# Attention of the second half on half sums and half differences of the features

**Profiler page.** One profiled execution on the slowest core, in us unless ns is written; L12 is line 12 of the kernel. 1 busy time (PEld: TensorE's weight loads), 2 busy tenths in 40 slices (PEclk: granted clock), 3 DMA queues, 4 the chain that ended last, 5 costly groups with the idle time before them and its releaser, 6 DMA issues.

```text
span 591.0 us, 8389 instructions; the slowest of 8 cores (588.6 to 591.0 us)
## 1 busy us (share of the span) xinstructions
PE 573.6 (97%) x2772; PEld 262.3 (44%) x2772; DVE 303.1 (51%) x451; ACT 179.3 (30%) x249; POOL 261.8 (44%) x423
## 2 busy tenths in 40 slices
PE   8889999999999999999999999999999999999994
PEld 3444444444444444444444444444444444444442
DVE  3886623364533331111332446988889887313222
ACT  3557841133312341222323223323333223001011
POOL 2677761166403341000002549999899990001010
PEclk9999999999999999999999999999999999999998
DMA  8982039464626456900105751553345500010101
GB/s 217 330 168 48 1 55 154 79 108 70 91 54 106 73 93 109 151 5 1 71 37 108 132 118 39 103 107 73 73 78 99 106 4 1 7 65 37 71 37 72
DMA packets 14202, 49.51 MB, mean 84 GB/s; under 512 B 1744, under 2 KB 3152, under 8 KB 13392
## 3 DMA queue, kind: packets, MB, share of 16 engines
q0 software_dynamic: 8544, 31.46, 32.4%
q1 hardware_dynamic: 5328, 17.45, 8.5%
q10 hardware_dynamic: 288, 0.07, 0.1%
HBM read 72.04 MB, written 8.39 MB: 136 GB/s over the span
## 4 chain that ended last, share of the span: by engine, by line
PE 87%; DMA 4%; DVE 3%; issue 3%; POOL 2%; ACT 1%; DVEq 0%; POOLq 0%; ACTq 0%; SPq 0%
PE pb L465 13%; PE pa L465 13%; PE pc L639 11%; PE pa L639 11%; PE pa L732 7%; PE pb L639 7%; PE pc L732 7%; PE pb L732 7%; PE pc L341 5%; PE psc L732 4%; DMA x<-xin 4%; PE pc L281 1%; PE pt L416 1%; PE pb L341 1%; POOL r L251 1%
## 5 line engine op out<-in xcount | busy, mean ns | idle before, releaser
L465 PE MATMUL pa<-x2t,wgu 128*128 128x512 f16 x384 | 87.6, 379 | 0.8 <-ACT sil L473 0.8
L465 PE MATMUL pb<-x2t,wgu 128*128 128x512 f16 x384 | 87.8, 379 | 0.0
L246 POOL TENSOR_SCALAR r<-mv 128x1 f32<-128x1 f32 x32 | 6.2, 194 | 176.6 <-DVE mv L652 166.0
L639 PE MATMUL pa<-wd,h 128*128 128x512 f16 x276 | 61.5, 379 | 0.0
L639 PE MATMUL pc<-wd,h 128*128 128x512 f16 x276 | 61.5, 379 | 0.0
L465 PEld LDWEIGHTS pa<-x2t,wgu 128*128 128x128 f16 x384 | 37.0, 98 | 44.7 <-issue 1.8
L465 PEld LDWEIGHTS pb<-x2t,wgu 128*128 128x128 f16 x384 | 37.1, 98 | 42.8
L341 PE MATMUL pc<-g,zt 128*128 128x512 bf16 x192 | 44.7, 379 | 0.9 <-ACT g L518 0.9
L478 DVE SCALAR_TENSOR_TENSOR h<-sil,pb 128x512 f16<-128x512 f16 x24 | 16.5, 687 | 54.5 <-PE pb L465 54.5
L660 DVE SCALAR_TENSOR_TENSOR x<-v,gf,x 128x1024 f32<-128x1024 f32 (+1 forms) x17 | 22.5, 1327 | 39.6 <-ACT v L658 39.6
L251 POOL TENSOR_TENSOR r<-r,nhf 128x1 f32<-128x1 f32 x64 | 38.3, 598 | 10.1 <-POOL r L246 0.9
(11 more groups left out here) (162 smaller groups left out, 881.5 us busy)
## 6 DMA issues: line engine op xcount, KB each, us to landing
wgu<-wgu POOLq DMA_DIRECT2D x24, 512.0 KB, 7.1
wp<-wgu POOLq DMA_DIRECT2D x22, 512.0 KB, 8.2
x<-xin SPq DMA_DIRECT2D x16, 512.0 KB, 8.0
out<-x SPq DMA_DIRECT2D x15, 512.0 KB, 2.6
wd<-wdt POOLq DMA_DIRECT2D x6, 1024.0 KB, 13.2
wph<-wgu POOLq DMA_DIRECT2D x2, 512.0 KB, 10.8
out<-x SPq DMA_DIRECT2D x2, 256.0 KB, 2.1
hkf<-hki SPq DMA_DIRECT2D x1, 394.5 KB, 6.6
```

Of the source, the lines that this page charges most:

```text
L246: return P.put("gpsimd", lambda e: e.tensor_scalar(dst, src, s1, s2, op0, op1), *toks)
L465: tok = P.put("tensor", lambda e_, d=d: e_.matmul(ten[:, 512 * half:512 * half + 512], WGU[s][:, 1024 * half + 128 * d:1024 * half + 128 * ...
L639: tok = P.put("tensor", lambda e_, fc=fc, e=e: e_.matmul(pair[:, 512 * fc:512 * fc + 512], (H, HB)[hf][e][:, 128 * tl:128 * tl + 128], WD[ ...
```

**Old kernel.**

- time, median of 3: 593.11 us (592.76 to 595.54)
- the profiled execution: 592.7 us, its span 591.0 us (cores 588.6 to 591.0)
- granted TensorE clock, cores: 0.996 to 0.998
- TensorE busy: 573.6 us, 97% of the span, 2,772 products
- VectorE busy: 303.1 us, 51%, 451 instructions
- ScalarE busy: 179.3 us, 30%, 249 instructions
- GpSimd busy: 261.8 us, 44%, 423 instructions
- chain that ended last: TensorE 87%, DMA 4%, VectorE 3%, issue 3%, GpSimd 2%, ScalarE 1%

**Computes.**

```python
def attn(x):                      # per sequence, x is [T, D] = [2048, 1024]
    bound = irfft(rfft(x) * rfft(bind_key))
    d = sigmoid(decay)
    decay_matrix = where(t >= s, d ** (t - s), 0)
    hologram = decay_matrix @ bound
    return x + gate * irfft(rfft(hologram) * conj(rfft(unbind_key)))

def ffn(x):                       # HIDDEN = 3072, weights int32 / 127
    return (silu(x @ wg.T) * (x @ wu.T)) @ wd.T

x = x + layernorm(attn(layernorm(x)))
x = x + layernorm(ffn(layernorm(x)))
```

**Change tried.** With the strip g as before, `gp` holds half the sum and `gm` half the difference of its two halves of 512 columns. The features of tiles 8 to 15 are folded before the scan: 0 to 511 of `xh` become the sums, 512 to 1023 the differences of the two halves. The carry is folded once, after chunk 1. Four products of `zt` with `gp` and four with `gm` then give two results p and q of 512 columns, and the output's halves are p + q and p - q, formed on VectorE in `v2_op`. The banks of the first half's scan and retrieval are exchanged (PB for PC and back), the strip is copied from PSUM by VectorE (`gc0`) and folded later (`gf0`), and the slots of the remaining work of the second half's tiles move. Tiles 0 to 7 keep sixteen products.

```diff
@@ -127,9 +127,10 @@
     SCA, SIG, LND, S8 = col("sca", 2), col("sig", 1), col("lnd", 1), col("s8", 8)
-    Z, NHF, ONCE = col("z", 1), col("nhf", 1), col("once", 1)
+    S8B = col("s8b", 8)
+    Z, NHF, ONCE, HG = col("z", 1), col("nhf", 1), col("once", 1), col("hg", 1)
     R1, NB1 = col("r1"), col("nb1")
-    SV, SQV, R2, NC2 = col("sv"), col("sqv"), col("r2"), col("nc2")
+    SV, SW, SQV, R2, NC2 = col("sv"), col("sw"), col("sqv"), col("r2"), col("nc2")
     SX, SQX, R3, NB3 = col("sx"), col("sqx"), col("r3"), col("nb3")
@@ -144,6 +145,12 @@
     ZT = [at(f"zt{c}", 4096, BF16, 8192, HOFF[b])[0] for c, b in enumerate((16, 8, 16, 16))]
+    XT = [at(f"xt{i}", 1024, F16, 2048, HOFF[14 + i])[0] for i in range(2)]
+    G32, _ = at("g32", 1024, F32, 4096, WDOFF + 5 * 8192)
+    GP, _ = at("gp", 896, BF16, 1792, WDOFF + 5 * 8192 + 4096)
+    GM, _ = at("gm", 896, BF16, 1792, WDOFF + 5 * 8192 + 4096 + 1792)
+    G2, _ = at("g2", 1024, F32, 4096, WDOFF + 4 * 8192)
     JNK = [at(f"jnk{i}", 1024, BF16, 2048, HOFF[6 + i])[0] for i in range(2)]
@@ -257,13 +264,33 @@
         ch, i = t // 4, t % 4
-        old = scan[0] if ch == 2 else (scan[2] if ch == 3 else None)
         if eng == "scalar":
             xh[t] = P.put("scalar", lambda e: e.activation(
-                XH[ch][i][:], X[t][:], AF.Identity, bias=NB1[:, t:t + 1], scale=R1[:, t:t + 1]), ln1[t], old)
+                XH[ch][i][:], X[t][:], AF.Identity, bias=NB1[:, t:t + 1], scale=R1[:, t:t + 1]), ln1[t])
         else:
             xh[t] = P.put("gpsimd", lambda e: e.tensor_scalar(
-                XH[ch][i][:], X[t][:], R1[:, t:t + 1], NB1[:, t:t + 1], ALU.mult, ALU.add), ln1[t], old)
+                XH[ch][i][:], X[t][:], R1[:, t:t + 1], NB1[:, t:t + 1], ALU.mult, ALU.add), ln1[t])
+    xtmp = {}
+    xf = [None] * TN
+    def xhat2(t, eng="gpsimd"):
+        if eng == "scalar":
+            xtmp[t] = P.put("scalar", lambda e: e.activation(
+                XT[t % 2][:], X[t][:], AF.Identity, bias=NB1[:, t:t + 1], scale=R1[:, t:t + 1]), ln1[t], xtmp.get(t % 2), scan[1])
+        else:
+            xtmp[t] = P.put("gpsimd", lambda e: e.tensor_scalar(
+                XT[t % 2][:], X[t][:], R1[:, t:t + 1], NB1[:, t:t + 1], ALU.mult, ALU.add), ln1[t], xtmp.get(t % 2), scan[1])
+    def xfold(t):
+        ch, i = t // 4, t % 4
+        old = scan[0] if ch == 2 else scan[2]
+        P.put("vector", lambda e: e.tensor_tensor(
+            XH[ch][i][:, 0:512], XT[t % 2][:, 0:512], XT[t % 2][:, 512:1024], ALU.add), xtmp[t], old, sig=False)
+        xh[t] = xtmp[t % 2] = P.put("vector", lambda e: e.tensor_tensor(
+            XH[ch][i][:, 512:1024], XT[t % 2][:, 0:512], XT[t % 2][:, 512:1024], ALU.subtract))
     def xhat_half(half, eng):
@@ -296,6 +323,10 @@
             ZT[ch][:].rearrange("p (d t) -> p d t", d=ND)[:, :, 511:512]), toks)
+        if ch == 1:
+            a = P.put("vector", lambda e: e.tensor_tensor(S8B[:, 0:4], S8[:, 0:4], S8[:, 4:8], ALU.add), s8[1])
+            b = P.put("vector", lambda e: e.tensor_tensor(S8B[:, 4:8], S8[:, 0:4], S8[:, 4:8], ALU.subtract))
+            s8[1] = P.put("vector", lambda e: e.tensor_copy(S8[:], S8B[:]), a, b)
     z0 = {}
@@ -343,6 +374,33 @@
                 z0[a // 4] if t == 0 else zt[ch][a], tk['gr'], tk['g1'], [free[k] for k in keys], sig=(a == ND - 1))
+    def retr2_mm(t):
+        ch, i = t // 4, t % 4
+        for a in range(ND):
+            g, off, lo = (GP, 384 - 128 * a, 0) if a < 4 else (GM, 896 - 128 * a, 512)
+            retr[t] = P.put("tensor", lambda e, a=a, g=g, off=off, lo=lo: e.matmul(
+                PC[:, lo:lo + 512], ZT[ch][:, 512 * a + 128 * i:512 * a + 128 * i + 128],
+                g[:, off:off + 512], start=(a % 4 == 0), stop=(a % 4 == 3)),
+                zt[ch][a], tk["gp"], free["pc"], free["pc1"], sig=(a == ND - 1))
+    def v2_op(t):
+        v, r1 = V[t % 2], R1[:, t:t + 1]
+        p, q = PC[:, 0:512], PC[:, 512:1024]
+        a = [P.put("vector", lambda e, lo=lo: e.scalar_tensor_tensor(
+            v[:, lo:lo + 512], X[t][:, lo:lo + 512], r1, p, ALU.mult, ALU.add), retr[t], ln1[t], x1[t - 2])
+            for lo in (0, 512)]
+        b = P.put("vector", lambda e: e.scalar_tensor_tensor(
+            v[:, 0:512], q, 1.0, v[:, 0:512], ALU.mult, ALU.add, accum_out=SV[:, t:t + 1]), a[0])
+        c = P.put("vector", lambda e: e.scalar_tensor_tensor(
+            v[:, 512:1024], q, -1.0, v[:, 512:1024], ALU.mult, ALU.add, accum_out=SW[:, t:t + 1]), a[1])
+        vv[t] = [b, c]
+        free["pc"] = free["pc1"] = c
+        sv2[t] = P.put("gpsimd", lambda e: e.tensor_tensor(SV[:, t:t + 1], SV[:, t:t + 1], SW[:, t:t + 1], ALU.add), b, c)
+    sv2 = {}
     def v_op(t, pair, keys):
@@ -366,7 +424,7 @@
         c = slice(t, t + 1)
-        a = ts(MA[:, c], SV[:, c], INV_D, NB1[:, c], ALU.mult, ALU.add, vv[t])
+        a = ts(MA[:, c], SV[:, c], INV_D, NB1[:, c], ALU.mult, ALU.add, vv[t], sv2.get(t))
         lna[t] = ts(TA[:, c], MA[:, c], MA[:, c], EPS, ALU.mult, ALU.subtract, a)
@@ -445,7 +503,8 @@
     def load_wd(i):
-        wd_tok.append(P.dma("gpsimd", WD[:, 4096 * i:4096 * i + 4096], wdt[:, 4096 * i:4096 * i + 4096], f"wd{i}"))
+        old = tk["gp"] if i == 4 else (retr[15] if i == 5 else None)
+        wd_tok.append(P.dma("gpsimd", WD[:, 4096 * i:4096 * i + 4096], wdt[:, 4096 * i:4096 * i + 4096], f"wd{i}", old))
     silt = [None, None]
@@ -496,10 +555,10 @@
-    SR = [(PA[:, 0:512], "pa0"), (PA[:, 512:1024], "pa1"), (PS[:], "ps"), (PB[:, 0:512], "pb0"), (PB[:, 512:1024], "pb1")]
-    RP = [(PC, ["pc"]), (PB, ["pb0", "pb1"])]
+    SR = [(PA[:, 0:512], "pa0"), (PA[:, 512:1024], "pa1"), (PS[:], "ps"), (PC[:, 0:512], "pc"), (PC[:, 512:1024], "pc1")]
+    RP = [(PB, ["pb0", "pb1"]), (PC, ["pc", "pc1"])]
     PLAN = """
-    dc0 st0 ln0 hc0 gm0 lm0 xz1:P xz0:A st1 sf0 gm1 gs0 ln1 zf1:A zf0:D gb0 le0 xh1:P st2 gs1 ln2 xh2:A st3
+    dc0 st0 ln0 hc0 gm0 lm0 xz1:P xz0:A st1 sf0 gm1 gs0 ln1 zf1:A zf0:D gb0 le0 xh1:P st2 gs1 ln2 xh2:A st3 gc0
     ra0 ln3 rb0 pw0 xh3:P st4 st5 ln4 sn0 sn2 en0:D sn1 ln5 en2:A st7 sn5 en1:A sn7 xh4:A sn3 xh5:P sn4 en3:D en5:A sn6
@@ -507,8 +566,8 @@
     up1 xo7 mp6 sx6 ga2 ev4:D sx7 lt6 hh0 tr5 up2 ev5:D mp7 xt6 lt7 si1 tr6 cc0 ga3 ev6:D xt7 hh1 si2 tr7
-    ln11 up3 hh2 ev7:A si3 xh11:P ga4 hh3 ln10 up4 si4 ga5 wl4 hh4 ln8 ln9 up5 si5 ga6 wl5 hh5 xh8:P xh9:A up6 si6 ga7
-    wl6 hh6 up7 si7 wl7 hh7 xh10:P
+    ln11 up3 hh2 ev7:A si3 xh11:P ga4 hh3 ln10 up4 gf0 si4 ga5 wl4 hh4 xf11 ln8 ln9 up5 si5 ga6 wl5 hh5 xh8:P
+    xh9:A up6 si6 xf8 xh10:P ga7 wl6 hh6 xf9 up7 si7 wl7 hh7 xf10
     """
@@ -518,14 +577,29 @@
             tk[f"pg{fc}"])
-        if fc == 1:
-            free["pc"] = tk["g1"]
+    def strip_copy():
+        free["pc"] = free["pc1"] = tk["g32"] = P.put("vector", lambda e: e.tensor_copy(G32[:], PC[:]), tk["g0"], tk["g1"])
+    def strip_fold():
+        hg = P.put("gpsimd", lambda e: e.tensor_scalar(HG[:], SCA[:, 1:2], 0.5, None, ALU.mult), ld_sca)
+        a = P.put("vector", lambda e: e.tensor_tensor(G2[:, 0:512], G32[:, 0:512], G32[:, 512:1024], ALU.add), tk["g32"])
+        b = P.put("vector", lambda e: e.tensor_tensor(G2[:, 512:1024], G32[:, 0:512], G32[:, 512:1024], ALU.subtract))
+        a = P.put("scalar", lambda e: e.activation(GP[:, 384:896], G2[:, 0:512], AF.Identity, bias=0.0, scale=HG[:]), hg, a)
+        b = P.put("scalar", lambda e: e.activation(GM[:, 384:896], G2[:, 512:1024], AF.Identity, bias=0.0, scale=HG[:]), b)
+        tk["gp"] = [b, P.put("vector", lambda e: e.tensor_copy(GP[:, 0:384], GP[:, 512:896]), a),
+                    P.put("vector", lambda e: e.tensor_scalar(GM[:, 0:384], GM[:, 512:896], -1.0, None, ALU.mult), b)]
     slots8 = list(itertools.islice(order(), 8))
         "ln": lambda t, g: ln1_small(t),
-        "xh": lambda t, g: xhat(t, g),
+        "xh": lambda t, g: xhat(t, g) if t < 8 else xhat2(t, g),
+        "xf": lambda t, g: xfold(t),
+        "gc": lambda t, g: strip_copy(),
+        "gf": lambda t, g: strip_fold(),
         "xz": lambda t, g: xhat_half(t, g),
@@ -577,20 +651,17 @@
     SB = [(PC[:, 0:512], "pc"), (PC[:, 512:1024], "pc1"), (PS[:], "ps")]
-    free["pc1"] = free["pc"]
     def scan_item(ch, d):
         scan_ev(ch, d, b, key)
-    def retr_item(t, fc):
-        retr_mm(t, fc, PC, ["pc", "pc1"])
-        if fc == 1:
-            v_op(t, PC, ["pc", "pc1"])
-            sq_op(t)
-            lna_pre(t)
-            lna_post(t)
+    def retr_item(t):
+        retr2_mm(t)
+        v2_op(t)
+        sq_op(t)
+        lna_pre(t)
+        lna_post(t)
     n = 8
@@ -598,13 +669,14 @@
         for t in range(4 * ch, 4 * ch + 4):
-            put_at(n, 1, lambda t=t: retr_item(t, 0))
-            put_at(n + 1, 1, lambda t=t: retr_item(t, 1))
-            put_at(n + 2, 1, lambda t=t: x1_op(t))
-            put_at(n + 3, 0, lambda t=t: (sqx_op(t), ln2_pre(t), ln2_post(t), c2_small(t)))
+            put_at(n, 1, lambda t=t: retr_item(t))
+            put_at(n + 1, 1, lambda t=t: x1_op(t))
```

(9 more changed lines are left out.)

**After the run.** Change in run time: -2.4%.

The changed kernel takes 579.32 us (median of four, the lowest 579.02), the kernel before 593.14 us beside it: a ratio of 0.9757, with a 95% interval of 0.9725 to 0.9789. One of the four executions took 686.92 us in a slower state of the chip, with one die's granted clock at 0.81 to 0.83, and all ratios here leave out such executions. In the profiled executions the spans of the eight cores fall from 590.0 to 576.0 us on average.

The account below looks back on a forecast made before the run. TensorE was taken to bound the kernel where the change acts. From 593.1 us, 13.6 for products came off and 0.8 for start and scan wait went on: 580.3, stated as 580.0 us, range 578.3 to 582.5.

Parts of the forecast that it names:

- The first step: From 105 us on, TensorE sets the pace, busy in every microsecond; no engine's wait ends last between the retrieval products.
- 64 x 0.213 = 13.6 us for the products: Retrieval of tiles 8 to 15: 64 of 128 products go, all on the path, at 0.213 us each, saving 13.6 us.
- The four VectorE passes: Update of tiles 8 to 15: four 512-column passes, about 2.8 us for 1.28 us per tile, off TensorE.
- VectorE is more than half idle: Second half's tiles: folds add two short passes per tile on VectorE, busy 12.6 of 30 us in that stretch.
- The strongest way to the other side: Tiles 8 to 15: passes hold back a bank, TensorE waits over 1.7 us per tile, ending at 594.5 us; slower 0.02.
- The start: Start of the kernel: VectorE's strip copy takes about 1.3 us, counted as 0.5 us of time lost, at most 1.5.
- The last fold: Before the third scan: the fold stands behind slot 7's last VectorE operation, adding 0.3 us to TensorE's 0.4 us wait.
- the sum: Whole kernel: 593.1 - 13.6 + 0.8 = 580.3 us, before the forecast was set at 580.0 us.
- late waits that "may be nothing": Closing allowance on the total: the late waits may be nothing, so 580.0 us was said in place of 580.3.

**Why the prediction was right.**

The main cause is shown: 64 products of 512 columns were taken from an engine that waits for nothing in that stretch. When each of the eight that are left was computed twice, with all else of the change in place, the stretch between the first and the last gate and up product grew by 13.8 us, from 188.7 to 202.5, and the kernel took 592.63 us, beside 593.20 for the kernel before and 579.32 for the changed one. The prediction had 580.0 us and a range of 578.3 to 582.5. The pace is 0.216 us per product, 13.8 us for 64; the other 0.6 us of the 14.4 by which the stretch became shorter are waits of TensorE, above all the one before the third scan.

Point by point:

- The first step, that TensorE paces the stage and never waits there for another engine: right. It is busy in 30.00 of 30 us at 150 to 180 us before and after.
- 64 x 0.213 = 13.6 us for the products: right in kind, a little small. The term came from a count of 141 products in 30 us; such a count reads high, since products are drawn 379 ns long and those that reach over the edges count too. Two starts in the timeline, 3.45 us apart with sixteen products between them, give 0.216 us, so 13.8 us, and the products put back gave the same 13.8.
- The four VectorE passes, counted at 2.8 us per tile for 1.28, cost nothing: right, they measured 22.3 us for eight tiles, TensorE waits for nothing from 85 to 270 us, and with the products back the kernel is no slower than before. But one of the reasons given, that VectorE is more than half idle, is weak. What counts is its cycle per tile in list order, with the waits for ScalarE in it. In the changed kernel that cycle follows TensorE's 8.6 us; with four passes more, 2.7 us, VectorE's own became 9.8 us, TensorE waited, and the time rose to 590.65 us. The strongest way to the other side, passes that hold back a bank, is thus a true mechanism, which lay less than 2.7 us of VectorE per tile away. Its 594.5 us is loosely added: 593.1 - 13.6 + 8 x 1.7 gives 593.1, and with 0.5 to 1.5 us for the start 593.6 to 594.6.
- The start, counted at 0.5 us for VectorE's copy of the strip: the profiled starts were 0.6 us later. In a kernel without the copy they were still 0.5 us later than before, while its time, 578.22 us, was 0.6 us less than the kernel with its products computed twice leaves for the changed one at that time (592.63 - 13.8). So the size came out, and the cause stays open between the copy and the exchanged banks.
- The last fold, counted at 0.3 us of wait more before the third scan: wrong in sign. The prediction placed the fold behind slot 7's last eviction and let TensorE wait for it on top of the old wait. The old wait of 0.3 to 0.4 us came from GpSimd, which normalized that tile after it had waited for the slot's end to issue a weight load (2.88 us in this timeline of the kernel before):

```profile
91.32 0.53 POOL L68 DMA_DIRECT2D wgu<-wgu  x1 [2.88 <-PE pb L465]
91.90 1.19 POOL L265 TENSOR_SCALAR xh<-x,r,nb 128x1024 f16<-128x1024 f32 x1
...
93.23 0.33 PE L281 MATMUL pc<-l,xh 128*128 128x256 f16 x2 [0.35 <-POOL xh L265]
```

The change puts the normalization ahead of that issue, and only two short folds, 0.42 us each, follow the last eviction. They end just as the scan's turn comes, and TensorE doesn't wait at all. In the timeline of the changed kernel:

```profile
88.38 1.19 POOL L283 TENSOR_SCALAR xt<-x,r,nb 128x1024 f16<-128x1024 f32 x1 [1.04 <-DVE xh L292]
...
91.94 0.42 DVE L290 TENSOR_TENSOR xh<-xt 128x512 f16<-128x512 f16 x1
92.27 0.42 DVE L292 TENSOR_TENSOR xh<-xt 128x512 f16<-128x512 f16 x1
...
92.79 0.71 PE L308 MATMUL pc<-l,xh 128*128 128x512 f16 x4
```

- What the prediction had not seen is that the moved slots earn something themselves. The kernel before with eight products of each of those tiles left out, and nothing else changed, took 580.22 us, 0.9 more than the changed one, and its stretch is 1.4 us longer. Its trace keeps the old wait before the third scan and has a new one of 0.7 us: the scan of the last chunk wants banks that VectorE empties late. By the timeline that is because GpSimd, with 4.3 us per slot in place of 5.2 for the same work, is behind with the powers; no run moved that work alone.

So the errors of the sum, 0.2 us on the products and 0.7 us on the wait before the third scan, both went the same way: taken from the sum's 580.3 us they leave 579.4, beside 579.3 measured. That it comes out to a tenth is luck in part, since the start's 0.5 us has no shown cause and the 0.7 rests on an old wait of 0.35 us by the view and 0.5 from start to start. That the forecast itself lay closer than its sum comes from the 0.3 us taken off for late waits that "may be nothing".

**What to carry to other kernels.**

When an engine is busy in every microsecond of a stage, instructions taken from it are worth their pace, start to start, and an identity that trades half of its products for additions elsewhere pays in full as long as the additions fit beside it. The price is to be sought in the other engine's cycle in list order, waits for third engines included, and not in its busy share: at half its time busy, VectorE here bore 2.4 us more per tile for nothing (1.5 for the passes, 0.9 for the folds), and 2.7 more on top of each of the eight tiles cost 11 us. Work that the shorter stage must still hide may have to be moved with it: in the old slots, a new wait of 0.7 us took a part of the gain.

**What the runs showed of the hardware.**

TensorE's clock dropped behind waits of 2.5 and 2.8 us, and not on every core. In the kernel with four passes more, TensorE waits 2.5 us before the scan of the last chunk and 2.8 us at 205 to 210 us, each time 7 to 9 us after a wait of 0.8. Behind the first the granted clock fell on five of the eight cores, from 1.00 to 0.50, the 1.2 GHz level, for some 3 us, and came back. The other three kept 1.00 there and fell behind the second (0.61 over 208 to 212 us on one of them), and two of the five fell behind both. Nothing in the program differs between the cores, and the waits agree to 0.01 us. In the other kernels no wait between the marks is over 0.8 us, and the clock doesn't fall there. The Trainium skill, "TensorE: Matmul & The Clock Gate", section "What's actually happening", says of the start of a kernel that the point of transition depends on where in a free-running window the first product lands; that cores of one run differ fits it, but no run here shows that it is the reason.
